# Expert results added straight into the output rows, with gates and token numbers carried in the expert rows

## Chip, cores, metric

One core of a Trainium2 chip. The metric is the device time of one execution in microseconds (us); the kernel before has a median of 1736.01 us over three runs (1728.48 to 1738.42). Layouts of inputs and output are made on the host and are not in it.

## The reference, cut to what matters

`T` is 2048 tokens (8 x 256) of width 512. An S4D-like generator makes `h`, a state-space mixer is added, and then a mixture of 32 experts with six per token, beside a shared expert:

```python
h = tok(x, ...)                               # (8, 256, 512)
h = h + mixer(layernorm(h), w_in, w_param, w_out)
h = h + ffn(layernorm(h), ...)

def ffn(xf, Wr, br, W1, W2, Ws1, Ws2):        # E=32, M=256, K=6
    s = sigmoid(xf @ Wr.T + br)
    idx = top6 of s inside the best 4 of 8 groups
    w = s[idx] / (sum of s[idx] + 1e-20) * 2.5
    acc = sum over e of gate[:, e] * (square(relu(xf @ W1[e].T)) @ W2[e].T)
    return square(relu(xf @ Ws1.T)) @ Ws2.T + acc
```

## The kernel before, in words

The order of all work is written out by hand, with semaphores; each engine has one program. `NT` is 16 token tiles of 128 rows.

**Main loop** (`iteration`, 16 times): token tile g is generated, projected and mixed, and one step later (g - 1) its feed-forward part follows. VectorE's `main_out` adds the output projection in bank 7 (TensorE L1217) to h (L830) and makes the second layer norm `xn2`. `route` (L840 to L882) finds the six experts and their gates, `place` (L888 to L898) the position of each row in its expert's list, `shared` (L902) adds the shared expert. POOL's `scatter` (L435) writes the normalised rows with six indirect DMAs to the experts' lists in DRAM (`expert_rows`), one per choice; SyncE's `store_h3` (L284) stores h plus shared expert to DRAM (`h_and_shared`). At the start SyncE fills the first 128 rows of each list with zeros (L289).

**Tables** (VectorE L943 to L969): from the counts per expert come the number of 128-row tiles per expert, the first list row of each tile and its first result row. The last tile of a list starts so that it ends with the list, and overlaps the one before.

**Expert loop**: one pass per tile, in order of experts; 108 tiles here. SyncE's `load_x` (L317) brings 128 list rows into a ring of four, VectorE copies them to `xs` (L976), TensorE transposes (L1052), multiplies by W1 (L1293), ScalarE squares the relu (L617, L619), TensorE multiplies by W2 into bank 3 (L1300), VectorE copies bank 3 to a ring of four (L985), SyncE's `store_y` (L324) stores it to `expert_results`. VectorE's order per tile is fixed:

```python
copy_x(tile + 1)
dve.wait_ge(y_free, tile + 1)
dve.wait_ge(y2_done, tile + 1)
dve.tensor_copy(y_ring[:, slot_of(tile)], bank[3][:, :]).then_inc(y_ready, 1)
```

TensorE transposes tile t + 1 between the two products of tile t. POOL loads the weights of expert e + 4 (1 MB, L465) once expert e is done; four experts' weights lie in SBUF.

**Combination** (after all expert tiles): for each token tile, POOL gathers six result rows per token with six indirect DMAs (L473), VectorE multiplies each by its gate and adds it to h plus shared (six operations, L1011), SyncE stores the tile in eight pieces (L346). Four buffers (`comb`) are in turn.

`wait_alone` (L45 to L50) is a wait on a register's value with an instruction of its own behind it; `Steps` links dependent operations of one engine by semaphore.

## Time and profile before

| | us |
|---|---|
| median of three runs | 1736.01 |
| profiled execution, device time | 1730.09 |
| its span, first to last instruction | 1728.5 |
| TensorE busy | 1438.4 (83%) |
| VectorE busy | 808.4 (47%) |
| ScalarE busy | 510.4 (30%) |
| POOL busy | 454.7 (26%) |

The mean granted TensorE clock is 0.941 of full speed. A timeline row gives start, duration (us), engine, line, operation, output and inputs, the number of instructions merged (x), and in brackets the engine's idle time before it and what ended it. PE is TensorE, PEld its weight loads, DVE VectorE, ACT ScalarE, SP SyncE; SPq and POOLq are their instruction queues. DMA landing times run from issue to completion.

### The profile page before, as it was taken

How to read it: one execution, taken by the hardware profiler on the slowest of the kernel's cores; microseconds unless marked ns; L12 is line 12 of the kernel's file. 1: busy time of each engine (PE TensorE's matmuls, PEld its weight loads, DVE VectorE, ACT ScalarE, POOL GpSimd, SP SyncE). 2: the span in 40 equal slices, each digit the busy share in tenths (PEclk: the TensorE clock that was granted, in tenths of full speed). 3: DMA queues.
4: the chain of work that ended last, by engine and by line, in shares of the span. 5: the costliest groups of instructions: out<-in, count | busy, mean ns of one | idle time of the engine just before them, and what ended most of it. 6: DMA issues, size and time to landing. Idle time of an engine off the chain costs nothing.

```text
span 1728.5 us, 35466 instructions
## 1 busy us (share of the span) xinstructions
PE 1438.4 (83%) x11154; PEld 1194.4 (69%) x11155; DVE 808.4 (47%) x2455; ACT 510.4 (30%) x1440; POOL 454.7 (26%) x535
## 2 busy tenths in 40 slices
PE   0699999999999999999999997799999888993000
PEld 0679889888988988988888895566666666662000
DVE  8545465456456455546544635222222222223675
ACT  0134224314313413422431440233333333331000
POOL 4231342343244134134224102000000000003775
PEclk9989999999999999999999998899999999997555
DMA  9300010010011011001001104355556565555886
GB/s 377 130 2 20 26 44 36 8 44 36 8 44 42 8 38 44 34 10 44 36 8 42 42 1 177 103 188 174 186 164 205 176 217 197 174 167 170 249 252 178
DMA packets 68732, 177.23 MB, mean 103 GB/s; under 512 B 10720, under 2 KB 12896, under 8 KB 63840
## 3 DMA queue, kind: packets, MB, share of 16 engines
q1 hardware_dynamic: 49312, 97.17, 16.3%
q0 software_dynamic: 19392, 79.71, 13.9%
q8 instruction: 15, 0.25, 0.1%
q14 instruction: 13, 0.11, 0.0%
HBM read 106.58 MB, written 70.25 MB: 102 GB/s over the span
## 4 chain that ended last, share of the span: by engine, by line
PE 59%; DVE 13%; DMA 8%; issue 8%; SPq 7%; POOL 5%; ACT 0%; DVEq 0%; POOLq 0%; ACTq 0%
PE bank L1066 28%; PE bank L1217 7%; PE bank L1300 4%; PE bank L1293 4%; DMA expert_results<-w_bx 4%; PE bank L1159 4%; DMA w_bx<-expert_rows 4%; PE bank L1121 3%; DVE gt L823 3%; POOL w_bx L473 3%; PE bank L1149 2%; PE bank L1052 2%; PE bank L1046 2%; SPq L324 2%; POOL w_r L473 1%
## 5 line engine op out<-in xcount | busy, mean ns | idle before, releaser
L985 DVE COPY w_bx<-bank 128x512 f32 x108 | 74.7, 692 | 339.1 <-PE bank L1300 310.5
L1066 PE MATMUL bank<-xT,w_bx 128*128 128x128 f32 x2048 | 232.1, 276 | 0.0
L1066 PEld LDWEIGHTS bank<-xT,w_bx 128*128 128x128 f32 x2048 | 230.8, 193 | 0.0
L429 POOL TENSOR_SCALAR_AFFINE_SELECT rd<-rd 128x512 f32<-128x512 f32 x64 | 40.6, 634 | 475.4 <-ACT rd L539 475.4
L1293 PEld LDWEIGHTS bank<-xT,w_bx 128*128 128x128 f32 x928 | 114.9, 197 | 48.7 <-issue 47.5
L617 ACT ACTIVATE us<-bank 128x128 f32<-128x128 f32 x216 | 59.9, 277 | 278.8 <-PE bank L1293 278.8
L435 POOL DMA_INDIRECT expert_rows<-xn,slot_now x96 | 94.7, 986 | 177.9 <-DVE macc L898 153.6
L503 ACT ACTIVATE bx<-bank 128x512 f32<-128x512 f32 x64 | 38.2, 597 | 327.9 <-PE bank L1066 327.9
L1217 PE MATMUL bank<-w_o,gt 128*128 128x512 f32 x256 | 117.5, 612 | 15.8 <-DVE gt L823 15.8
L1293 PE MATMUL bank<-xT,w_bx 128*128 128x128 f32 x928 | 117.8, 282 | 14.7 <-issue 14.0
L1066 PEld LDWEIGHTS bank<-xT,w_c 128*128 128x128 f32 x1024 | 116.8, 192 | 12.1 <-issue 12.1
L1293 PEld LDWEIGHTS bank<-xT,w_o 128*128 128x128 f32 x800 | 95.9, 192 | 40.2 <-issue 40.2
L1066 PE MATMUL bank<-xT,w_c 128*128 128x128 f32 x1024 | 122.5, 278 | 0.0
L1052 PE MATMUL bank<-ident,xn 128*128 128x128 f32 x564 | 88.2, 280 | 39.9 <-DVE xn L750 19.0
L1066 PE MATMUL bank<-xT,w_r 128*128 128x128 f32 x1024 | 118.2, 276 | 0.0
L1066 PEld LDWEIGHTS bank<-xT,w_r 128*128 128x128 f32 x1024 | 115.6, 192 | 0.0
L1217 PEld LDWEIGHTS bank<-w_o,gt 128*128 128x128 f32 x256 | 79.2, 315 | 47.2 <-DVE gt L823 19.5
L1300 PE MATMUL bank<-w_bx,us 128*128 128x512 f32 x232 | 111.0, 602 | 0.0
L1293 PE MATMUL bank<-xT,w_o 128*128 128x128 f32 x800 | 99.0, 277 | 10.8 <-issue 10.8
L1052 PEld LDWEIGHTS bank<-ident,xn 128*128 128x128 f32 x564 | 67.7, 145 | 51.6 <-DVE xn L750 20.7
L418 POOL TENSOR_TENSOR wd<-tp 64x512 f32<-64x512 f32 x64 | 96.0, 1500 | 4.4
L1300 PE MATMUL bank<-w_o,us 128*128 128x512 f32 x200 | 95.1, 598 | 0.0
(260 smaller groups left out, 2299.8 us busy)
## 6 DMA issues: line engine op xcount, KB each, us to landing
w_bx<-expert_rows SPq DMA_DIRECT2D x112, 256.0 KB, 2.7
expert_results<-w_bx SPq DMA_DIRECT2D x108, 256.0 KB, 2.0
w_bx<-in_experts POOLq DMA_DIRECT2D x14, 1024.0 KB, 6.0
w_o<-in_experts POOLq DMA_DIRECT2D x14, 1024.0 KB, 6.0
expert_rows<-x2T SPq DMA_DIRECT2D x32, 256.0 KB, 3.0
w_bx<-in_w_bx SPq DMA_DIRECT2D x1, 4096.0 KB, 14.7
h_and_shared<-h SPq DMA_DIRECT2D x16, 256.0 KB, 2.0
w_c<-in_w_c SPq DMA_DIRECT2D x1, 2048.0 KB, 19.0
```

The lines of the kernel that those rows point to most:

```text
L418: last = pool.tensor_tensor(wd[lanes, i, :, hh, :, :], V(0), V(1), op)
L435: pool.indirect_dma_start(out=lists, out_offset=bass.IndirectOffsetOnAxis(ap=slot_now[:, k:k + 1], axis=0), in_=xn2[:, :], in_offset=None) ...
L473: pool.indirect_dma_start(out=comb[par][:, D * k:D * k + D], out_offset=None, in_=results[0:NT * P * TOPK, :], in_offset=bass.IndirectOffs ...
L617: act.activation(hu[:, m, :], bank[m][:, 0:P], ACT.Relu).then_inc(relu_step, 1)
L823: last = tt(part, part, y, ALU.mult)
L985: dve.tensor_copy(y_ring[:, slot_of(tile)], bank[3][:, :]).then_inc(y_ready, 1)
L1052: mm = pe.transpose(dst[:, P * k:P * k + P], src(k), ident[:, :])
L1066: mm = pe.matmul(dst[:, P * m:P * m + P], w[:, k, cols + P * m:cols + P * m + P], xT[:, k, :], start=(k == 0), stop=(k == KT - 1))
L1159: mm = pe.matmul(bank[4 + k % 2][:, P * i:P * i + P], bx_ck[0:DS, ck, :], ct_ck[:, ck // 2, ck % 2, :], start=True, stop=True)
L1217: mm = pe.matmul(bank[7][:, :], gt[:, :, k], w_o[:, k, :], start=(k == 0), stop=(k == 7))
L1293: mm = pe.matmul(bank[m][:, 0:P], w1[par][:, k, P * m:P * m + P], xsT[:, k, :], start=(k == 0), stop=(k == KT - 1))
L1300: mm = pe.matmul(bank[3][:, :], hu[:, m, :], w2[par][:, m, :], start=(m == 0), stop=(m == 1))
```

## The change

Rows are now 560 columns (`ROW`): 512 of xn2, 32 gates (zero for experts not chosen), then the token's number. They are scattered and loaded as before. `h_and_shared` and `expert_results` go: `store_h3` writes h plus shared expert to the output itself, whose rows are now in order of token tile (the host reorders them), with 128 spare rows behind. In the expert loop VectorE takes from a tile's rows the gate of its own expert and the row number (a spare row for rows that belong to the tile before), multiplies bank 3 by the gate into one of two buffers `y_pair`, and POOL adds the 128 rows into the output with one indirect DMA (`compute_op=ALU.add`). The first add of an expert waits for all adds of earlier experts (`added_before`, two more table rows); adds of one expert don't wait for each other. A buffer is written again after its add has landed. The experts' weights are issued by SyncE, between x loads. Gathers, gate products and the output stores of the combination go.

```diff
+ROW = D + EXP + 16
+IDCOL = D + EXP
...
-        xn2 = sb("xn2", [P, D])
+        row = sb("row", [P, ROW])
+        xn2 = row[:, 0:D]
...
-        lists = nc.dram_tensor("expert_rows", [EXP * CAP, D], F32, kind="Internal").ap()
-        results = nc.dram_tensor("expert_results", [NT * P * TOPK + P, D], F32, kind="Internal").ap()
-        h3_dram = nc.dram_tensor("h_and_shared", [NT, P, D], F32, kind="Internal").ap()
+        lists = nc.dram_tensor("expert_rows", [EXP * CAP, ROW], F32, kind="Internal").ap()
+        sums_dram = t["out"]
+        out_tiles = sums_dram.rearrange("(g p) d -> g p d", p=P)
...
-        x_ring, y_ring = w_bx[:, 2, :], w_bx[:, 3, :]
-        xs, xsT, hu = xn[:, :], xT, us[:, 0:2, :]
-        CB = 4
-        comb = [w[:, :, :].rearrange("p k n -> p (k n)") for w in (w_c, w_r, w_bx[:, 0:2, :], w_bx[:, 2:4, :])]
+        x_ring = w_bx[:, 2:4, :].rearrange("p k n -> p (k n)")
+        y_pair = [w_c[:, i, 0:D] for i in range(2)]
+        xs, xsT, hu = row, xT, us[:, 0:2, :]
...
+        def added_before(engine, tile, par):
+            return engine.value_load(table[0:1, 1 + par, bass.ds(tile, 1)], min_val=16, max_val=16 * (P // 2 + 1))
...
-                sp.dma_start(tile_of(h3_dram, g), h2[:, :]).then_inc(s_h3, 16)
+                sp.dma_start(tile_of(out_tiles, g), h2[:, :]).then_inc(s_h3, 16)
...
-                             x2T[:, :, :].rearrange("p k t -> p (k t)")).then_inc(zeros_in, 16)
+                             row[:, :]).then_inc(zeros_in, 16)
+            sp.dma_start(out_tiles[NT], row[:, 0:D]).then_inc(s_h3, 16)
...
-            def store_y(tile):
-                row = result_row(sp, tile)
-                wait_alone(sp, y_ready, tile + 2, waited_sp)
-                wait_alone(sp, y_out, 16 * (tile + 1), waited_sp)
-                sp.dma_start(results[bass.ds(row, P), :], y_ring[:, slot_of(tile)]).then_inc(y_out, 16)
-                sp.sem_inc(y_free, 1)
...
+            def load_expert(four, par, more):
+                base, n = expert_of(sp, WB * four + par)
+                with sp.Fori(0, n) as i:
+                    load_x(base + i + RING)
+                if more:
+                    wait_alone(sp, y2_done, base + n, waited_sp)
+                    sp.dma_start(w_exp[par], t["experts"][bass.ds(WB * four + par + WB, 1)].rearrange("o p n -> (o p) n")
+                                 ).then_inc(w_in[par], 16)
...
-            with sp.Fori(0, tiles) as tile:
-                store_y(tile)
-                load_x(tile + RING)
...
-            with pool.Fori(0, EXP // WB - 1) as four:
-                for par in range(WB):
-                    e = WB * four + par
-                    base, n = expert_of(pool, e)
-                    wait_alone(pool, y_ready, base + n + 1, waited_pool)
-                    pool.dma_start(w_exp[par], t["experts"][bass.ds(e + WB, 1)].rearrange("o p n -> (o p) n")).then_inc(w_in[par], 16)
...
-            pool.wait_ge(rings_done, 1)
-            def gather(four, par):
-                wait_alone(pool, pick_ready, CB * four + par + 1, waited_pool)
-                for k in range(TOPK):
-                    pool.indirect_dma_start(out=comb[par][:, D * k:D * k + D], out_offset=None, in_=results[0:NT * P * TOPK, :],
...
+            pool.wait_ge(s_h3, 16 * (NT + 1))
+            def add_rows(par):
+                pool.indirect_dma_start(out=sums_dram, out_offset=bass.IndirectOffsetOnAxis(ap=add_to[par][:, 0:1], axis=0),
+                                        in_=y_pair[par], in_offset=None, compute_op=ALU.add).then_inc(added[par], 16)
+            pool.wait_ge(y_ready, 2)
+            add_rows(0)
+            pool.wait_ge(y_ready, 3)
+            pool.wait_ge(added[0], 16)
+            add_rows(1)
+            with pool.Fori(1, all_pairs(pool)) as pr:
+                for par in range(2):
+                    earlier = [added_before(pool, 2 * pr + par, i) for i in range(2)]
+                    wait_alone(pool, y_ready, 2 * pr + par + 2, waited_pool)
+                    for i in range(2):
+                        wait_alone(pool, added[i], earlier[i], waited_pool)
+                    add_rows(par)
+            for par in range(2):
+                wait_alone(pool, added[par], 16 * all_pairs(pool), waited_pool)
...
-                    dve.wait_ge(s_h3, 16 * g)
+                    dve.wait_ge(s_h3, 16 * g + 16)
...
+                else:
+                    dve.wait_ge(zeros_in, 16 * EXP)
+                    dve.wait_ge(s_h3, 16)
...
-                K(tt(oh[:, 1, :, :], oh[:, 0, :, :], s.unsqueeze(1).broadcast_to([P, TOPK, EXP]), ALU.mult))
-                K(dve.tensor_reduce(posf[:, 0:TOPK], oh[:, 1, :, :], AX.X, ALU.add))
-                K(dve.tensor_reduce(gsum[:, 0:1], posf[:, 0:TOPK], AX.X, ALU.add))
+                dve.wait_ge(mask_ready, g + 1)
+                K(tt(row[:, D:D + EXP], msk[:, :], s, ALU.mult))
+                K(dve.tensor_reduce(gsum[:, 0:1], row[:, D:D + EXP], AX.X, ALU.add))
                 K(ts_(gsum[:, 1:2], gsum[:, 0:1], 1e-20, None, ALU.add))
                 K(dve.reciprocal(gsum[:, 1:2], gsum[:, 1:2]))
-                ts_(gate[:, bass.ds(g, 1), 0:TOPK].rearrange("p a k -> p (a k)"), posf[:, 0:TOPK], gsum[:, 1:2], SCALE, ALU.mult, ALU.mult)
+                K(ts_(token[:, :], token[:, :], float(P), None, ALU.add))
+                dve.tensor_copy(row[:, IDCOL:IDCOL + 1], token[:, :])
+                ts_(row[:, D:D + EXP], row[:, D:D + EXP], gsum[:, 1:2], SCALE, ALU.mult, ALU.mult)
                 rs_.end()
...
+            of_all = tv[:, 704:704 + 5 * EXP].rearrange("p (a e) -> p a e", a=5)
...
+            B(ts_(pairs[:, 0:1], tiles[0:1, EXP - 1:EXP], 1.0, None, ALU.add))
+            B(ts_(pairs[:, 0:1], pairs[:, 0:1], 1, None, ALU.arith_shift_right))
...
+            B(ts_(of_all[:, 3, :], before, number[:, 0:1], -float(P), ALU.subtract, ALU.mult))
+            B(tt(start, of_all[:, 3, :], lists_of, ALU.min))
+            B(stt(of_all[:, 0, :], iota[:, :], float(CAP), start, ALU.mult, ALU.add))
+            B(dve.tensor_copy(of_all[:, 1, :], before))
+            B(dve.tensor_copy(of_all[:, 2, :], iota[:, :]))
+            B(tt(of_all[:, 3, :], of_all[:, 3, :], start, ALU.subtract))
+            B(tt(of_all[:, 4, :], rows, start, ALU.subtract))
+            B(tt(of_all, of_all, inside.unsqueeze(1).broadcast_to([P, 5, EXP]), ALU.mult))
+            B(dve.tensor_reduce(of_tile[:, 0:5], of_all, AX.X, ALU.add))
+            B(ts_(half_base[:, 0:1], of_tile[:, 1:2], 1.0, None, ALU.add))
+            B(dve.tensor_copy(half_base[:, 1:2], of_tile[:, 1:2]))
+            B(ts_(half_base[:, 0:2], half_base[:, 0:2], 1, None, ALU.arith_shift_right))
+            B(dve.tensor_copy(of_tile[:, 5:7], half_base[:, 0:2]))
+            B(ts_(of_tile[:, 5:7], of_tile[:, 5:7], 16.0, 16.0, ALU.mult, ALU.max))
+            spread = bx[:, 0:3 * P].rearrange("p (a t) -> p a t", a=3)
+            for k in range(3):
+                last = ts_(spread[:, k, :], ident[:, :], of_tile[:, 2 + k:3 + k], None, ALU.mult)
+            last.then_inc(first_rows_ready, 1)
             dve.wait_ge(turned, 1)
...
+            B(dve.tensor_copy(table[:, :, 0:P], bank[4][0:1, 0:3 * P].rearrange("p (a t) -> p a t", a=3)))
+            dve.memset(expert_at[:, P:], 0.0)
+            dve.memset(valid_at[:, P:], 0.0)
+            B(dve.tensor_copy(expert_at[:, 0:P], bank[5][:, 0:P]))
+            B(ts_(valid_at[:, 0:P], bank[5][:, P:2 * P], number[:, 0:1], None, ALU.is_le))
+            stt(valid_at[:, 0:P], bank[5][:, 2 * P:3 * P], number[:, 0:1], valid_at[:, 0:P], ALU.is_gt, ALU.mult).then_inc(table_ready, 1)
...
-                dve.tensor_copy(xs, x_ring[:, slot_of(tile)]).then_inc(xs_ready, 1)
+                dve.tensor_copy(xs[:, :], x_ring[:, slot_of(tile)]).then_inc(xs_ready, 1)
+                of_x(tile, par)
+            def of_x(tile, par):
+                meta.start(tile)
+                dve.wait_ge(xs_ready, tile + 1 + RING)
+                meta.link(stt(only[:, :], iota[:, :], expert_at[:, bass.ds(tile, 1)], xs[:, D:D + EXP], ALU.is_equal, ALU.mult,
+                              accum_out=own_gate[:, par:par + 1]))
+                meta.link(stt(own_row[:, par:par + 1], xs[:, IDCOL:IDCOL + 1], spare[:, 0:1], valid_at[:, bass.ds(tile, 1)],
+                              ALU.subtract, ALU.mult))
+                meta.end()
...
-            with dve.Fori(0, all_tiles(dve)) as tile:
-                copy_x(tile + 1)
-                dve.wait_ge(y_free, tile + 1)
-                dve.wait_ge(y2_done, tile + 1)
-                dve.tensor_copy(y_ring[:, slot_of(tile)], bank[3][:, :]).then_inc(y_ready, 1)
...
+            def two_tiles(pr, first=False):
+                for par in range(2):
+                    tile = 2 * pr + par
+                    copy_x(tile + 1, 1 - par)
+                    if not first:
+                        dve.wait_ge(added[par], 16 * pr)
+                    dve.wait_ge(y2_done, tile + 1)
+                    tt(add_to[par][:, 0:1], own_row[:, par:par + 1], spare[:, 0:1], ALU.add)
+                    ts_(y_pair[par], bank[3][:, :], own_gate[:, par:par + 1], None, ALU.mult).then_inc(y_ready, 1)
+            two_tiles(0, first=True)
+            with dve.Fori(1, all_pairs(dve)) as pr:
+                two_tiles(pr)
...
+            wait_alone(pe, y_ready, all_tiles(pe) + 1, waited_pe)
+            pe.sem_inc(y2_done, 1)
...
-    t["out"] = nc.dram_tensor("out_0", (NB, NH, D), F32, kind="ExternalOutput").ap()
+    t["out"] = nc.dram_tensor("out_0", (NT * P + P, D), F32, kind="ExternalOutput").ap()
...
-    return r.results[0]["out_0"]
+    rows = np.asarray(r.results[0]["out_0"])[:NT * P].reshape(NT, NB, NH // NT, D)
+    return np.ascontiguousarray(rows.transpose(1, 0, 2, 3).reshape(NB, NH, D))
...
```

VectorE in the expert loop, before (`xn` is `xs`, `bank` is bank 3 in L985):

```order
L975 REGISTER_ALU [waits x_tile_loaded]
L976 ISA [waits xs_transposed]
L976 COPY xn<-w_bx 128x512
L985 ISA [waits expert_y_done,y_slots_freed]
L985 COPY w_bx<-bank 128x512
```

and now, for one tile of the two in a pass (`row` is `xs`, `w_c` holds the two y buffers):

```order
L982 ISA [waits xs_transposed]
L982 COPY row<-w_bx 128x560
L988 REGISTER_ALU
L989 ISA [waits xs_ready]
L989 SCALAR_TENSOR_TENSOR only,own_gate<-iota,expert_at,row 128x32
L72 ISA
L991 REGISTER_ALU [waits meta_step]
L991 SCALAR_TENSOR_TENSOR own_row<-row,spare,valid_at 128x1
L72 REGISTER_ALU
L1005 REGISTER_ALU [waits meta_step]
L1007 TENSOR_TENSOR add_to<-own_row,spare 128x1 [waits expert_y_done,expert_y_added0]
L1008 TENSOR_SCALAR w_c<-bank,own_gate 128x512
```

Gate and row number stand between the copy of x and the eviction, and the eviction waits for the add that read its buffer.

POOL in the expert loop, before, for one expert (`w_bx` holds weights):

```order
L249 TENSOR_LOAD experts
L249 ISA x2
L250 ISA
L250 TENSOR_LOAD experts
L250 ISA x2
L48 ISA
L465 ISA [waits expert_y_ready]
L465 DMA w_bx<-in_experts 128x2048
```

and now, for one tile:

```order
L268 TENSOR_LOAD table
L268 ISA x3
L268 TENSOR_LOAD table
L268 ISA x2
L50 REGISTER_ALU
L445 DMA out<-w_c,add_to 2176x512 [waits expert_y_ready,expert_y_added0,expert_y_added1]
```

POOL's weight loads are gone; one add per tile stands there, behind the waits for earlier adds.

SyncE now, at the end of an expert's x loads:

```order
L321 DMA w_bx<-expert_rows 128x560
L325 REGISTER_ALU
L325 COMPARE_AND_BRANCH
L50 REGISTER_ALU
L329 ISA [waits expert_y_done]
L329 DMA w_bx<-in_experts 128x2048
```

The weights of expert e + 4 stand behind expert e's x loads and hold up the next ones; the y stores are gone.

## Rows read from the trace of the kernel before

**Rows 1.** Busy time by stretch: us, PE, PEld, DVE, ACT, POOL, PEclk, DMA share, GB/s

```profile
1092.00:1576.00 484.00, 443.12 (x2592) 324.71 (x2591) 121.80 (x219) 180.54 (x540) 14.88 (x28) 0.99 0.54 178
...
1576.00:1728.00 152.00, 0.00 (x0) 0.00 (x0) 92.13 (x173) 0.00 (x0) 104.65 (x96) 0.50 0.74 224
```

**Rows 2.** Chain of waits: start, us, what; a store, then two gathers

```profile
1410.33 4.74 DMA expert_results<-w_bx
...
1657.15 0.95 POOL w_r L473
1658.40 0.95 POOL w_r L473
```

**Rows 3.** Timeline at the edges of the combination

```profile
1574.24 0.69 DVE L985 COPY w_bx<-bank 128x512 f32 x1 [3.81 <-PE bank L1300]
...
1713.57 13.19 SPq L346 DMA_DIRECT2D out<-w_bx  x16
```

**Rows 4.** Timeline of one expert tile

```profile
1403.31 0.69 DVE L985 COPY w_bx<-bank 128x512 f32 x1 [2.70 <-PE bank L1300]
...
1404.02 0.43 DVE L976 COPY xn<-w_bx 128x512 f32 x1
...
1404.56 0.47 PEld L1052 LDWEIGHTS bank<-ident,xn 128*128 128x128 f32 x4
...
1407.25 0.69 DVE L985 COPY w_bx<-bank 128x512 f32 x1 [2.80 <-PE bank L1300]
```

**Rows 5.** Timeline where the expert changes

```profile
1318.83 0.69 DVE L985 COPY w_bx<-bank 128x512 f32 x1 [2.81 <-SPq L325]
...
1319.72 2.05 PE L1293 MATMUL bank<-xT,w_bx 128*128 128x128 f32 x16 [1.16 <-issue]
...
1324.19 0.69 DVE L985 COPY w_bx<-bank 128x512 f32 x1 [4.23 <-PE bank L1300]
```

**Rows 6.** Timeline of POOL in the expert stage: weight issues

```profile
1152.28 0.53 POOL L465 DMA_DIRECT2D w_o<-in_experts  x1 [3.92 <-DVE w_bx L985]
...
1408.70 0.53 POOL L465 DMA_DIRECT2D w_o<-in_experts  x1 [14.85 <-DVE w_bx L985]
```

**Rows 7.** Timeline of POOL in the main loop: last of six scatters, next operation

```profile
236.18 0.96 POOL L435 DMA_INDIRECT expert_rows<-xn,slot_now  x1 [0.30 <-issue]
239.54 0.29 POOL L402 TENSOR_TENSOR tp<-c_in,q 128x64 f32<-128x64 f32 x1 [2.40 <-DMA expert_rows<-xn,slot_now]
```

**Rows 8.** Landings, from the tile views: x loads, then y stores

```profile
DMA to landing us min/median/max: 2.4/2.7/6.6
...
DMA to landing us min/median/max: 2.0/2.0/7.0
```

**Rows 9.** DMA queues, 1092 to 1576 us: packets, MB, share of 16 engines

```profile
q1 hardware_dynamic: 31105, 56.64, 35.4%
q0 software_dynamic: 4032, 29.36, 18.2%
```

**Rows 10.** Timeline of the tables

```profile
1079.23 0.96 POOL L435 DMA_INDIRECT expert_rows<-xn,slot_now  x1 [0.30 <-issue]
1079.26 0.19 DVE L955 CAST experts<-tv 1x64 int32<-1x64 f32 x1
1079.48 0.19 DVE L956 TENSOR_TENSOR tv<-tv 128x32 f32<-128x32 f32 x1
...
1083.25 0.41 DVE L969 CAST table<-bank 1x256 int32<-1x256 f32 x1 [1.11 <-PE bank L1271]
```

**Rows 11.** Timeline: a scalar operation on 512 columns of SBUF

```profile
1059.84 0.55 DVE L750 TENSOR_SCALAR xn<-h,mv,rs 128x512 f32<-128x512 f32 x1
```

**Rows 12.** Output projection, L1217: ns min/median/max, first and last start; who waited

```profile
L1217 PE MATMUL bank<-w_o,gt x256: 592/592/1244, 119.9 to 1055.1; 128*128 128x512 f32 x128
...
  DVE h L830: 111.0, 16
```

**Rows 13.** Timeline of SyncE: the zero stores

```profile
30.85 25.76 SPq L289 DMA_DIRECT2D expert_rows<-x2T  x32
```

More of the change, by code:

```diff
@@ L355, in _ @@
-            for par in range(CB):
-                store_out(NT // CB - 1, par)
-            for par in range(CB):
-                sp.wait_ge(o_out[par], 16 * NB * NT // CB)
+            with sp.Fori(0, EXP // WB - 1) as four:
+                for par in range(WB):
+                    load_expert(four, par, True)
+            for par in range(WB):
+                load_expert(EXP // WB - 1, par, False)
+            wait_alone(sp, x_in, 16 * (all_tiles(sp) + RING + 1), waited_sp)
         @block.gpsimd
@@ L598, in _ @@
             iteration(0, first=True)
-            act.wait_ge(zeros_in, 16 * EXP)
             with act.Fori(1, NT - 1) as g:
@@ L950, in _ @@
             W = lambda k: tv[:, 512 + EXP * k:512 + EXP * (k + 1)]
-            before, tiles, rows, start, inside, both = W(0), W(1), W(2), W(4), W(5), tv[:, 768:768 + 2 * EXP]
-            B(dve.tensor_copy(tv[:, 512:512 + 4 * EXP], bank[5][:, 0:4 * EXP]))
-            dve.tensor_copy(behind[:, :], W(3))
+            before, tiles, rows, lists_of, start, inside = (W(k) for k in range(6))
+            of_all = tv[:, 704:704 + 5 * EXP].rearrange("p (a e) -> p a e", a=5)
+            B(dve.tensor_copy(tv[:, 512:512 + 3 * EXP], bank[5][:, 0:3 * EXP]))
@@ L961, in _ @@
-            B(ts_(start, before, number[:, 0:1], -float(P), ALU.subtract, ALU.mult))
-            B(tt(start, start, rows, ALU.min))
-            B(stt(both[:, 0:EXP], iota[:, :], float(CAP), start, ALU.mult, ALU.add))
-            B(tt(both[:, EXP:], start, W(3), ALU.add))
-            pair = both.rearrange("p (a e) -> p a e", a=2)
-            B(tt(pair, pair, inside.unsqueeze(1).broadcast_to([P, 2, EXP]), ALU.mult))
-            dve.tensor_reduce(first_rows[:, :], pair, AX.X, ALU.add).then_inc(first_rows_ready, 1)
@@ L1021, in wait_out @@
-            def wait_out(four, par):
-                if isinstance(four, int) and four == 0:
-                    return
-                dve.wait_ge(o_out[par], 16 * NB * four)
-            for par in range(CB):
-                picks(par, par)
-            for par in range(CB):
-                combine(0, par)
-            with dve.Fori(1, NT // CB - 1) as four:
-                for par in range(CB):
-                    combine(four, par)
-            for par in range(CB):
-                combine(NT // CB - 1, par, last=True)
+            dve.tensor_copy(xs[:, :], x_ring[:, 0:ROW]).then_inc(xs_ready, 1)
@@ L1269, in _ @@
             pe.wait_ge(first_rows_ready, 1)
-            for k in range(2):
-                mm = pe.matmul(bank[4][0:1, P * k:P * k + P], first_rows[:, k:k + 1], ident[:, :], start=True, stop=True)
-            mm.then_inc(turned, 1)
+            for k, column in enumerate((0, 5, 6)):
+                pe.matmul(bank[4][0:1, P * k:P * k + P], of_tile[:, column:column + 1], ident[:, :], start=True, stop=True)
+            pe.matmul(bank[5][:, 0:3 * P], ones[:, :], bx[:, 0:3 * P], start=True, stop=True).then_inc(turned, 1)
             def turn_x(tile):
```

118 lines of the change are left out of this document (31 added, 87 removed).

## The prediction

> **What bounds the kernel now.** I read the busy time by stretches first, then the chain of waits, then the timeline where the chain was thin. The stretches [rows 1] divide the end of the span in two. From 1092 to 1576 us TensorE is busy for 443 of 484 us: the 108 expert tiles. From 1576 to 1728 us TensorE does nothing; POOL is busy for 104.65 of 152 us and the 16 DMA engines for 0.74 of the time: the combination. The chain of waits [rows 2] runs there through POOL's indirect gathers, 1.25 us from one start to the next. The timeline [rows 3] sets the edges: the last expert result leaves its bank at 1574.24 + 0.69 = 1574.93 us, and the last stores end the span at 1728.5. So the combination costs 1728.5 - 1574.9 = **153.6 us**, with nothing of the experts beside it.
>
> In the expert stage I read one tile [rows 4]: two evictions in a row start 3.94 us apart. Behind the eviction VectorE copies the next x tile (ends 1404.45), and TensorE's transposing weight loads start at 1404.56. After the wake-up of some 0.05 us, only about 0.06 us of slack is left on that path. Where the expert changes [rows 5], two evictions stand 5.36 us apart. POOL issues an expert's weights at each change; where one expert has a single tile, it waits only 3.92 us between two such issues [rows 6]. The reference's inputs give lists of 7, 6, 1, 3, 5, 4, 3, 5, 5, 5, 3, 5, 1, 2, 4, 5, 2, 1, 4, 2, 1, 4, 2, 2, 3, 6, 3, 5, 5, 1, 2, 1 tiles: 108 tiles, 31 changes, six experts of one tile.
>
> **The change, part by part.** *The combination goes*: -153.6 us of span, 96 gathers, 96 multiply-adds and 128 stores.
>
> *The last add stands behind the last eviction.* POOL needs about 0.3 us to wake, then issues and waits for the landing. The nearest row is a scatter with plain writes [rows 7]: 0.96 us of issue, and POOL's next instruction starts 2.40 us after it, 3.4 us together. That is the lower end. An add must also read the destination. No row shows this, so I bound the extra. A whole tile load takes 2.7 us to land [rows 8]: the upper end. One more bare pass of a 256 KB tile over the engines is the lower end: queue q1 spent 35.4% of 484 us [rows 9] on 109 x loads and 108 y stores of that size, 0.79 us each. I take the middle, 1.75 us. An undisturbed add is then b = 0.96 + 2.40 + 1.75 = **5.1 us** (bounds 3.4, if the read were free, and 6.1), and the end costs 0.4 + 5.1 = **+5.5 us**.
>
> The Trainium skill ("Collectives: The Full Stack", on why ReduceScatter is half of AllGather) says that an adding DMA is slow because of two source reads per chunk, not because of the sum. By that rule alone the extra is one more pass, 0.79 us, b is 4.2 us, and nearly all stalls below vanish; the sum would be about 1605 us. No run here shows an add yet.
>
> *Adds beside expert weights.* At a change the new weights (1 MB; queue q0 spent 18.2% of 484 us on 28 of them [rows 9], 3.1 us each) are issued as soon as the old expert's last product is done, just ahead of that tile's add. The store that followed such an issue (1408.70 us [rows 6]) took 4.74 us to land [rows 2], the slowest 7.0 us [rows 8]. So a = 0.96 + 4.74 + 1.75 = **7.5 us** (bounds 3.4, an unhindered write, and 0.96 + 7.0 + 6.6 = 14.6, a slowest store and a slowest load [rows 8] end to end).
>
> *The new wait at each change.* An expert's first add must wait until all earlier adds have landed, since other experts add to the same output rows. There are only two y buffers: the third tile after the change may leave its bank only when that first add has landed. From the old expert's last eviction's end to the start of that third eviction there are 5.36 + 2 x 3.94 - 0.69 = 12.55 us. Needed are 0.3 + a + 0.3 + b + 0.1 = 13.3 us. VectorE stands still for 0.75 us, the x copy behind it too, and TensorE with it, since the slack is only 0.06 us: 31 x 0.75 = **+23 us**. A single-tile expert puts another a into the chain: 21.1 us needed against 12.55 + 5.36 = 17.9, thus 3.2, which is 2.4 more than counted; five of the six have work behind them: **+12 us**. Behind POOL's waits stand only later adds. Its own time per tile (an issue of 1.25 us [rows 2] and two loads from the table, for which I allow 1 us) fits in 3.94.
>
> *VectorE's work on the loop.* Per tile the path gains the row index before the eviction (small operations start 0.22 us apart where each waits for the one before [rows 10]; this one need not, I take half, 0.1), a multiply by the gate in place of a copy (in SBUF a scalar operation took 0.55 us [rows 11] against the copy's 0.43 [rows 4], so 0 to 0.12 more, I take 0.06), and 48 more columns of x (0.04): 0.2 us, less 0.06 of slack, for the 76 tiles that don't follow a change: 76 x 0.14 = **+11 us** (0 to 15). At a change TensorE waits for its expert's numbers anyway, 1.16 us [rows 5]. Gate and row extraction come behind the copy and in front of a wait of over 2 us: nothing.
>
> *The tables.* VectorE's chain of dependent small operations starts them 0.22 us apart [rows 10]. It gets 12 more links (2.6 us), two more 128-column diagonals (0.5), three matmuls' worth of wider PSUM (0.8) and four operations of about 0.3 behind them (1.2): **+5.1 us**. The last scatter [rows 10] was due to land at 1080.19 + 2.4 = 1082.6, just ahead of the table at 1083.25 + 0.41, so it hides nothing of this.
>
> *At nothing*: y stores and result-row loads leave SP; the weights move from POOL to SP and share q1 with the x loads. SP now waits for y2_done before them, about 2 us longer than for the x copy, and an x load may stand behind 3.1 us of weights; the ring is four tiles (16 us) ahead, which covers it; uncovered, x would come those 5 us late at a change. Expert rows grow by 9%: a scatter must land before the next norm, and VectorE stands idle before that norm anyway, 111 us in 16 times, for the output projection [rows 12]. The routing's few saved operations only lengthen that same wait. Zeroing ends its issues at 30.85 + 25.76 = 56.6 us [rows 13]; the new wait for it stands behind the first output projection, which starts at 119.9 [rows 12]. Uncovered, either would cost its landing, some 3 us, once or per iteration.
>
> **The sum.** 1574.9 + 5.5 + 5.1 + 23 + 12 + 11 = 1632.5 us of span; the profiled execution took 1.6 us more than its span (1730.1 against 1728.5), so 1634.1, which is 96 less. The median of the runs shown, 1736.0, lies 5.9 above the profiled one; against it the forecast is **1640 us**.
>
> **The rivals.** *A: the adds hide wholly.* If the extra is one bare pass of 0.79 us, b is 4.2, a 6.5 and the need 11.4 us, under 12.55. For it speaks that the engines are busy only 0.54 of the stage [rows 1]; the add's two passes make it (2 x 0.79 + 0.86 + 0.82) / 4.47 = 0.73. Then 1574.9 + 4.6 + 5.1 + 5 to 11, and 1.6 + 5.9 for the basis: about 1597 to 1603 us. (This is the case that the Trainium skill's sentence above describes.)
>
> *B: the adds cost about 1.5 us more each than I take* (a 9, b 6.6, need 16.3). Then 3.75 us per change, 116 us, and 5 x 4 more at single tiles: 1632.5 - 35 + 136 + 7.5 = 1741 us, **slower**. It is one mechanism: the serial pair of adds at each change. It decides from a + b = 15.4 us on, where 31 x 3.55 and the single tiles eat the 132 us that the other terms leave; I take 12.6. For it speaks that the slowest store and load are far longer than the median [rows 8] and that the weights come first at each change; against it that it needs both adds to be long, while the second starts after the weights have landed.
>
> *C: the DMA engines become the bound.* If an add takes four passes instead of two, a tile needs 4 x 0.79 + 0.86 + 0.82 = 4.8 us of engines in a 4.47 us period: 108 x 0.4 = 43 us more than A, and longer landings: about 1670 us.
>
> *D: the change doesn't do what it says*, for instance because all adds pile up behind the experts. Two buffers forbid it: at most two are open at the last eviction.
>
> **Chances.** My forecast and its surroundings (1610 to 1660) 0.42; A 0.25; C or a half-way B (1660 to 1715) 0.18; beyond that up to no change 0.04; B 0.11; D under 0.01. Two measurements of this kernel differ by up to 0.5% without cause, 9 us, so "same" is 1727 to 1745. Faster 0.86, same 0.03, slower 0.11. The range takes in A and most of C: 1594 to 1710 us.
>
> **What would show it.** Right: no gathers, TensorE active to a few us before the end; under the expert loop VectorE's eviction waits for DMA of the output at changes of expert, most at single tiles; POOL's add lands 4 to 6 us after its issue away from weights, 6 to 9 beside them; evictions in an expert 4.05 to 4.1 us apart; DMA share about 0.7 in the stage; the tables 5 us later. Wrong: landings over 8 us everywhere (then B), or VectorE never waiting for an add (then A), or a drop of the granted clock in the expert stage, which is 0.99 now [rows 1] and which I leave at that.

## The result, and the profile after

| | before | after |
|---|---|---|
| median of the runs beside each other, us | 1734.78 (1728.48 to 1738.42, 4 runs) | 1664.74 (1662.63 to 1666.37, 4 runs) |
| profiled execution, us | 1730.09 | 1662.63 |
| its span, us | 1728.5 | 1660.8 |

The ratio is 0.960, 95% interval [0.957, 0.963]: faster by 4%. The forecast was 1640 us, in a range of 1594 to 1710; on its own basis (the profiled execution) it said 1634.1, and 1662.6 came, 28.5 more.

The stretches of after answer to [rows 1] (columns as there). The expert stage is longer than before, and only 13.9 us follow the last eviction (to 1646.92).

```profile
1117.00:1647.00 530.00, 451.36 (x2592) 326.02 (x2592) 179.50 (x648) 184.98 (x541) 168.84 (x107) 0.98 0.74 168
1647.00:1660.80 13.80, 0.00 (x0) 0.00 (x0) 0.00 (x0) 0.00 (x0) 1.55 (x1) 0.63 0.16 20
```

Events that both traces have divide the difference of the spans, 67.7 us, completely: the last scale of a norm in the main loop (1059.84 us before [rows 11], 1080.67 after), the first eviction of an expert tile (1098.30 and 1123.91), the last one's start (1574.24 [rows 3] and 1646.18) and the end.

| part | before | after | change | forecast |
|---|---|---|---|---|
| main loop, to the last norm scale | 1059.8 | 1080.7 | +20.8 | 0 |
| tables, to the first eviction | 38.5 | 43.2 | +4.8 | +5.1 |
| 107 distances between expert evictions | 475.9 | 522.3 | +46.3 | +46 (23 + 12 + 11) |
| end, from the last eviction's start | 154.3 | 14.6 | -139.6 | -148.1 (-153.6 + 5.5) |

**The expert stage.** These are the waits of two engines in it (engine, line, who ended the wait: us in total, times, longest). VectorE stands 189.5 us for a landed add, and POOL for an earlier expert's add 151.6 us:

```profile
DVE add_to L1007 <- DMA out<-w_c,add_to: 189.5, 54, 8.9
DVE add_to L1007 <- PE bank L1278: 130.5, 54, 4.4
DVE row L982 <- DMA w_bx<-expert_rows: 2.1, 1, 2.1
...
POOL out L445 <- DVE w_c L1008: 207.3, 54, 24.0
POOL out L445 <- DMA out<-w_c,add_to: 151.6, 30, 9.9
```

The timeline shows how it goes at a change of expert. The old expert's weights are replaced at 1566.89. The eviction of its last tile had started at 1565.89, and that of the next expert's first tile starts at 1570.78. The latter's add may be issued only at 1575.93. The second tile's eviction, at 1575.13, had to wait for the add of 1567.63, and before the third, at 1581.23, VectorE has stood 4.25 us for the add of 1575.93; and TensorE's transposing weight loads wait for the x copy behind it:

```profile
1565.89 0.74 DVE L1008 TENSOR_SCALAR w_c<-bank,own_gate 128x512 f32<-128x512 f32 x1
...
1566.89 0.35 SPq L329 DMA_DIRECT2D w_bx<-in_experts  x1
1567.63 1.56 POOL L445 DMA_INDIRECT out<-w_c,add_to  x1 [2.35 <-DVE w_c L1008]
...
1570.78 0.74 DVE L1008 TENSOR_SCALAR w_c<-bank,own_gate 128x512 f32<-128x512 f32 x1
...
1575.13 0.74 DVE L1008 TENSOR_SCALAR w_c<-bank,own_gate 128x512 f32<-128x512 f32 x1
...
1575.93 1.74 POOL L445 DMA_INDIRECT out<-w_c,add_to  x1 [6.74 <-DVE w_c L1008]
...
1581.23 0.16 DVE L1007 TENSOR_TENSOR add_to<-own_row,spare 128x1 uint32<-128x1 f32 x1 [4.25 <-DMA out<-w_c,add_to]
...
1582.46 0.42 PEld L1030 LDWEIGHTS bank<-ident,row 128*128 128x128 f32 x4 [1.30 <-DVE row L982]
```

The chain of waits has the landings of these two adds (start, us):

```profile
1567.63 7.40 DMA out<-w_c,add_to
1575.93 5.22 DMA out<-w_c,add_to
```

(The 6.74 us in front of 1575.93 are put down to VectorE, whose multiply was over long before; the wait ended with the landing at 1575.03.) The mean distance from the eviction before, by the tile's place in its expert, was 5.34 us for the first tile (5.00 before), 4.63 for the second (4.55), **5.73 for the third (4.19)**, 4.06 and 4.15 for the fourth and fifth (3.98 and 3.94). The worst are at experts of one or two tiles: 10.84 and 9.73 us at two with a single tile, 10.25 at one with two.

**The adds** in numbers: POOL's issue takes 1.56 us. From the start of the issue to the landing, by the semaphore's updates in the trace, the median was 4.9 us for adds inside an expert, 7.0 for an expert's last add, which goes beside the weights, and 5.1 for its first. I had taken b = 5.1 and a = 7.5. From the end of the eviction to the issue POOL needed 1.0 us where nothing held it, at least 0.8, not 0.3.

**The end.** The last eviction, the last add, and then an instruction that I had not reckoned with, POOL's drain at the program's end (POOLq is POOL's sequencer):

```profile
1646.18 0.74 DVE L1008 TENSOR_SCALAR w_c<-bank,own_gate 128x512 f32<-128x512 f32 x1
1648.71 1.55 POOL L445 DMA_INDIRECT out<-w_c,add_to  x1 [4.11 <-DMA out<-w_c,add_to]
```

```profile
L80 POOLq DRAIN  x1: 6482/6482/6482, 1653.7 to 1653.7; - x1
```

**The main loop** should have been untouched, and is 20.8 us longer. The scale of the norm into xn (duration in ns min/median/max) took 546 ns in the median before; now, the same instruction:

```profile
L732 DVE TENSOR_SCALAR xn<-h_new,mv,rs x16: 546/1181/1186, 61.0 to 1007.2; 128x512 f32<-128x512 f32 x16
```

The timeline of one iteration, first before, then after, shows a neighbour. Before, VectorE's scale starts 0.20 us ahead of POOL's 128x512 product; after, 0.18 us behind it:

```profile
365.79 0.55 DVE L750 TENSOR_SCALAR xn<-h_new,mv,rs 128x512 f32<-128x512 f32 x1
365.99 1.27 POOL L413 TENSOR_TENSOR tp<-w,z 128x512 f32<-128x512 f32 x1 [0.26 <-POOL w L407]
```

```profile
365.73 1.08 POOL L395 TENSOR_TENSOR tp<-w,z 128x512 f32<-128x512 f32 x1 [0.26 <-POOL w L389]
365.91 1.18 DVE L732 TENSOR_SCALAR xn<-h_new,mv,rs 128x512 f32<-128x512 f32 x1
```

The same holds in 12 iterations of either trace. One suspect for POOL's earlier start stands in VectorE's order. POOL's scatter waits for the operation on macc. Before, two small copies stood between slot_now and macc, 0.48 us from start to start; after, 0.20 us:

```profile
414.52 0.17 DVE L894 SCALAR_TENSOR_TENSOR slot_now<-tixf,posf 128x6 uint32<-128x6 f32 x1
414.81 0.17 DVE L896 COPY chosen<-tixf 128x6 f32 x1
414.92 0.17 DVE L897 COPY place_in<-posf 128x6 f32 x1
415.00 0.18 DVE L898 TENSOR_TENSOR macc<-macc,msk 128x32 f32<-128x32 f32 x1
```

```profile
415.29 0.17 DVE L881 SCALAR_TENSOR_TENSOR slot_now<-tixf,posf 128x6 uint32<-128x6 f32 x1
415.49 0.19 DVE L883 TENSOR_TENSOR macc<-macc,msk 128x32 f32<-128x32 f32 x1
```

The scale is on the path, and TensorE waits longer for the gated result (gt) ahead of the output projection. A steady iteration takes 62.97 us in place of 62.07 where the granted clock stays at 1.00, and 64.66 in seven iterations in which it falls to its lower level (0.5, that is 1.2 GHz) during that projection, which then takes 8.96 us in place of 7.26. The group of the output projection (busy us, mean ns, idle before it), before and after:

```profile
L1217 PE MATMUL bank<-w_o,gt 128*128 128x512 f32 x256 | 117.5, 612 | 15.8 <-DVE gt L823 15.8
```

```profile
L1195 PE MATMUL bank<-w_o,gt 128*128 128x512 f32 x256 | 129.3, 663 | 26.6 <-DVE gt L805 26.6
```

### The profile page after: what moved, and what is told of

Read it like the earlier page. It is cut to its first block, busy times and chain, and to the rows that moved or that the text cites. A ratio compares the mean times of both kernels' runs of the same rounds, so it can differ in the third digit from the quotient of the medians.

```text
span 1660.8 us, 35548 instructions
## 1 busy us (share of the span) xinstructions
PE 1459.9 (88%) x11156; PEld 1196.8 (72%) x11157; DVE 782.5 (47%) x2715; ACT 514.6 (31%) x1440; POOL 507.2 (31%) x521
## 4 chain that ended last, share of the span: by engine, by line
PE 57%; DMA 23%; DVE 14%; issue 4%; SPq 2%; POOLq 0%; ACT 0%; POOL 0%; DVEq 0%; ACTq 0%
PE bank L1044 29%; DMA w_bx<-expert_rows 14%; DMA out<-w_c,add_to 8%; PE bank L1195 8%; PE bank L1137 4%; PE bank L1099 4%; DVE gt L805 3%; PE bank L1278 2%; PE bank L1127 2%; PE bank L1024 2%; PE bank L1271 2%; PE bank L1030 1%; DVE ct L793 1%; PE bank L1117 1%; DVE xn L732 1%
## 5 line engine op out<-in xcount | busy, mean ns | idle before, releaser
L445 POOL DMA_INDIRECT out<-w_c,add_to x108 | 170.4, 1578 | 378.4 <-DVE w_c L1008 207.3
L1007 DVE TENSOR_TENSOR add_to<-own_row,spare 128x1 uint32<-128x1 f32 x108 | 17.3, 160 | 320.0 <-DMA out<-w_c,add_to 189.5
L1195 PE MATMUL bank<-w_o,gt 128*128 128x512 f32 x256 | 129.3, 663 | 26.6 <-DVE gt L805 26.6
L417 POOL DMA_INDIRECT expert_rows<-row,slot_now x96 | 96.0, 1000 | 174.2 <-DVE macc L883 149.8
L1030 PE MATMUL bank<-ident,row 128*128 128x128 f32 x500 | 79.9, 283 | 68.0 <-DVE row L982 56.2
L1044 PEld LDWEIGHTS bank<-xT,w_c 128*128 128x128 f32 x1024 | 116.8, 192 | 12.1 <-issue 12.1
L1030 PEld LDWEIGHTS bank<-ident,row 128*128 128x128 f32 x500 | 57.5, 144 | 78.3 <-DVE row L982 64.2
## 6 DMA issues: line engine op xcount, KB each, us to landing
w_bx<-in_w_bx SPq DMA_DIRECT2D x1, 4096.0 KB, 14.6
```

What stands on the lines that cost most here:

```text
L417: pool.indirect_dma_start(out=lists, out_offset=bass.IndirectOffsetOnAxis(ap=slot_now[:, k:k + 1], axis=0), in_=row[:, :], in_offset=None) ...
L445: pool.indirect_dma_start(out=sums_dram, out_offset=bass.IndirectOffsetOnAxis(ap=add_to[par][:, 0:1], axis=0), in_=y_pair[par], in_offset= ...
L1030: mm = pe.transpose(dst[:, P * k:P * k + P], src(k), ident[:, :])
L1044: mm = pe.matmul(dst[:, P * m:P * m + P], w[:, k, cols + P * m:cols + P * m + P], xT[:, k, :], start=(k == 0), stop=(k == KT - 1))
L1195: mm = pe.matmul(bank[7][:, :], gt[:, :, k], w_o[:, k, :], start=(k == 0), stop=(k == 7))
```

## The experiments

My theory of the main loop (phase): the missing 0.28 us on VectorE let POOL start earlier, and its product then falls on the norm's scale. Rivals: the wider scattered rows, and the reworked gate sum. Of the expert stage: with two buffers, an expert's last add and the next one's first stand one behind the other, and the third eviction waits for both. Rivals: adds too slow by themselves, or transfers that the DMA engines can't carry.

Each ratio is to runs of the kernel before that were taken beside the experiment; their median was 1730.48 us for the two on copies, four buffers and the final waits, and 1731.50 for the rest. After was taken beside a median of 1734.78, so a difference of an experiment to after's 1664.74 is uncertain by some 4 us.

**The two copies put back** (after as the base):

```
                 rs_.end()
+                dve.tensor_copy(chosen[:, 0:4], tixf[:, 1, 0:4])
+                dve.tensor_copy(chosen[:, 4:8], posf[:, 0:4])
                 tt(macc[:, :], macc[:, :], msk[:, :], ALU.add).then_inc(slot_ready, 1)
```

> The changed kernel with two 128x4 copies put back on VectorE, ahead of the operation that tells POOL that the slots are ready (the changed kernel had dropped two such copies of 128x6; here they go to a scratch tile and serve nothing). The main loop of the changed kernel ends 20.8 us later than before. Theory (phase): without the copies POOL runs some 0.26 us earlier in each iteration, so that one of its 128x512 operations falls on VectorE's scale of the norm (546 ns before, 1181 after), and the late gate makes TensorE wait. Then with the copies the scale is back at about 0.55 us, the loop ends 17 to 21 us earlier, and the time is 1643 to 1648 us. Rival 1 (wider rows): the 9% longer scattered rows slow the loop; then nothing changes, 1664 us. Rival 2: the reworked gate sum of the routing does it; again 1664 us.

Measured: 1637.03 us, ratio to before 0.944 [0.939, 0.948], 27.7 us less than after, by *adding* two operations, and 6 us below what I expected. The last norm scale is at 1058.28 us, 22.4 earlier than in after, all steady iterations are back at 62.07 us, and the scale is

```profile
L733 DVE TENSOR_SCALAR xn<-h_new,mv,rs x16: 545/545/547, 60.8 to 984.8; 128x512 f32<-128x512 f32 x16
```

In no steady iteration does the granted clock fall during the output projection. Wider rows and the gate sum are both still there: both rivals fall.

**The same the other way round**, in the kernel before:

```
                 rs_.end()
+                tt(macc[:, :], macc[:, :], msk[:, :], ALU.add).then_inc(slot_ready, 1)
                 dve.tensor_copy(chosen[:, bass.ds(g, 1), 0:TOPK].rearrange("p a k -> p (a k)"), tixf[:, 1, 0:TOPK])
                 dve.tensor_copy(place_in[:, bass.ds(g, 1), 0:TOPK].rearrange("p a k -> p (a k)"), posf[:, 0:TOPK])
-                tt(macc[:, :], macc[:, :], msk[:, :], ALU.add).then_inc(slot_ready, 1)
```

> The kernel before, with only the order of three VectorE operations changed: the one that tells POOL that the slots are ready stands ahead of the two small copies (chosen, place_in) in place of behind them. Theory (phase): POOL is some 0.2 us earlier, the scale of the norm goes from 0.55 to about 1.18 us, the main loop gets up to 20 us longer and the time goes from 1735 to 1745 to 1755 us, though nothing was added. Rivals (wider rows, the routing's gate sum): neither is in this kernel, so it stays at 1735 us or gets slightly faster.

Measured: 1750.91 us, ratio 1.009 [1.006, 1.012]: slower by 0.9%, by an order alone that lets an engine go *earlier*. The last norm scale is at 1082.68 us (+22.8), eight projections of the steady loop take 8.96 us in place of 7.26, and the collision is there:

```profile
367.10 1.08 POOL L413 TENSOR_TENSOR tp<-w,z 128x512 f32<-128x512 f32 x1 [0.26 <-POOL w L407]
367.28 1.18 DVE L750 TENSOR_SCALAR xn<-h_new,mv,rs 128x512 f32<-128x512 f32 x1
```

**Four y buffers** (after as the base):

```
-        y_pair = [w_c[:, i, 0:D] for i in range(2)]
+        y_quad = [w_c[:, i, 0:D] for i in range(4)]
...
-        added = [sem(f"expert_y_added{i}") for i in range(2)]
+        added = [sem(f"expert_y_added{i}") for i in range(4)]
...
+                    before = tiles_before(pool, 4 * qd + i)
+                    wait_alone(pool, y_ready, 4 * qd + i + 2, waited_pool)
+                    for k in range(4):
+                        wait_alone(pool, added[k], ((before + 3 - k) // 4) * 16, waited_pool)
+                    add_rows(i)
```

> The changed kernel with four y buffers, four row-index tiles and four counts of landed adds in place of two; the table of tiles gets one row less. Theory (serial pair of adds with two buffers): VectorE's stalls at the third tile after a change of expert and at single-tile experts vanish; the third tile's mean distance goes from 5.73 us towards the 4.19 before, single-tile experts from about 10 us to under 6, and the time falls by 35 to 45 us to 1620 to 1630 us, of which 1 us is the shorter table chain. Rival (DMA engines or POOL are the bound: loads of x and weights come late because of the adds): the distances stay, TensorE waits for x or weights in place of VectorE for the adds, and the time stays above 1655 us.

Measured: 1616.15 us, ratio 0.931 [0.927, 0.935], 48.6 less than after. The mean distance is 4.44 us, as before the change (4.45), the third tile's 4.16; single-tile experts take 4.8 to 5.5. VectorE's wait for adds is all but gone, and x tiles are what is late next:

```profile
DVE add_to L1002 <- PE bank L1273: 241.9, 106, 4.5
DVE row L977 <- DMA w_bx<-expert_rows: 21.6, 20, 3.0
DVE add_to L1002 <- DMA out<-w_c,add_to: 6.6, 2, 4.1
```

So four buffers give back all that the stage had lost: (4.88 - 4.44) x 107 = 47 us. An add inside an expert is as slow as in after (5.1 us) and the DMA share is 0.81 (1119 to 1601 us), higher than in after; neither bounds the stage. Room for y is not all that changed, though: an expert's last add landed in 5.2 us, not 7.0. SyncE issues the weights 3.0 us behind that add here (median), and 1.7 us ahead of it in after.

**The final waits on SP** (after as the base; the two lines move from POOL's end to SP's):

```
             for par in range(2):
-                wait_alone(pool, added[par], 16 * all_pairs(pool), waited_pool)
+                wait_alone(sp, added[par], 16 * all_pairs(sp), waited_sp)
```

> The changed kernel with the two final waits for landed adds moved from POOL to SP, so that POOL has nothing to do after it has issued the last add. POOL's closing drain takes 6.48 us behind the landing of the last add. Theory (the drain is a fixed piece of work of POOL's): it now runs beside the landing and the time falls by 3 to 5 us. Rival (the drain waits for the transfers themselves, or its length counts from the landing): nothing changes.

Measured: 1661.33 us (1647.54 to 1664.21), ratio 0.956 [0.950, 0.961] against after's 0.960 [0.957, 0.963]: the times don't tell them apart. The trace does: the drain now starts right with the last issue (1650.72) and takes 9.26 us in place of 6.48, so that the span ends 9.4 us after the last issue's start, where it ended 12.1 us after it in the changed kernel. The drain is neither a fixed piece that hides nor a wait that counts only from the landing (1653.64 in after); 2.7 us went between the last issue and the end.

```profile
L80 POOLq DRAIN  x1: 9257/9257/9257, 1650.6 to 1650.6; - x1
```

**A write for the add** (after as the base; `compute_op=ALU.add` dropped):

> The changed kernel with the scattered addition replaced by a scattered plain write of the same rows; the sum over a token's experts is left out. It measures what the add's read costs. By the prediction's sum a write takes 3.4 us from issue to landing against 5.1 for an add, and the third tile after a change, 5.73 us behind the second now, falls back to 4.2 to 4.5; the stage's mean distance from 4.88 to about 4.55 us. Rival (the issue on POOL and the wake-ups make the length, not the read): issue to landing stays at 4.9 us or more, and the distances stay.

Measured: 1600.23 us in one run. From issue to landing 3.25 us in the median over all, 2.7 inside an expert, against 5.28 and 4.9 with addition: the extra is 2.0 to 2.2 us, where I had 1.75. 0.6 of it is POOL's own issue, 955 ns in place of 1578 (groups of after and of this run):

```profile
L445 POOL DMA_INDIRECT out<-w_c,add_to x108 | 170.4, 1578 | 378.4 <-DVE w_c L1008 207.3 <-DMA out<-w_c,add_to 151.6 <-issue 19.5
```

```profile
L445 POOL DMA_INDIRECT out<-w_c,add_to x108 | 103.1, 955 | 382.8 <-DVE w_c L1008 206.8 <-DMA out<-w_c,add_to 167.7 <-issue 8.3
```

The queue's share of the 16 engines (packets, MB, share; after over 533 us, then this run over 470 us) gives 0.376 x 533 / 107 = 1.87 us of engines for an add and 0.155 x 470 / 107 = 0.68 for a write, with nearly twice the packets for an add at the same MB:

```profile
q0 software_dynamic: 15408, 28.06, 37.6%
```

```profile
q0 software_dynamic: 8595, 28.20, 15.5%
```

The stalls are gone (mean distance 4.30 us, where I expected 4.55; third tile 4.00). Two buffers suffice for writes.

The distances add up to 459.8 us, 16 *less* than before the change (475.9). What differs are VectorE's waits for x, first before, then in this run (TensorE idled 14.0 us for that copy before, 0.3 us here):

```profile
DVE xn L976 <- DMA w_bx<-expert_rows: 20.4, 15, 3.0
```

```profile
DVE row L982 <- DMA w_bx<-expert_rows: 2.2, 1, 2.2
```

Before, SyncE stood 32.9 us in 18 times for the landing of a y store, between its x loads. That this is what made x late was not tested by itself.

The last write landed 2.70 us after its issue, the last add of the changed kernel 4.93; yet the drain took 8.9 us here and 6.5 there, so that it ended 11.7 and 11.5 us after that issue. Its end went with the issue, not with the landing.

**Small weights** (after as the base):

```
-                    sp.dma_start(w_exp[par], t["experts"][bass.ds(WB * four + par + WB, 1)].rearrange("o p n -> (o p) n")
+                    sp.dma_start(w_exp[par][:, 0:256], t["experts"][bass.ds(WB * four + par + WB, 1)].rearrange("o p n -> (o p) n")[:, 0:256]
```

> The changed kernel loading 256 of 2048 columns of each expert's weights inside the expert loop (128 KB in place of 1 MB; the other columns keep the weights of an earlier expert, so seven eighths of the weights of 28 experts are left out). It asks whether the weights make the last add of an expert slow. Theory (they do): the last add of an expert lands in 4.9 us like the others in place of 7.0, the pair of adds at a change then needs 1.0 + 4.9 + 1.0 + 4.9 = 11.8 us against the 12.55 there are, the third tile's distance falls from 5.73 us to 4.2 to 4.5 and long waits at single-tile experts go from about 10 us to 6 to 7. Rival (adds are slow at a change for another reason, for instance that they touch rows of all lists): the last add keeps 6.5 us or more and the stalls stay.

Measured: 1604.03 us in one run. An expert's last add lands in 4.8 us (median; 7.0 in after), the mean distance is 4.34, the third tile's 4.29, the worst single-tile expert 5.78. The adds themselves are as slow as in after (4.9). Either a quicker last add or one more pair of buffers removes most of the stall: the two adds in a row miss the time there is by little.

**Three edits together**: four buffers, the two copies, the final waits on SP.

> Three edits together on the changed kernel: four y buffers, the two small VectorE copies back in the main loop, the final waits on SP. If their effects add up (four buffers -48 us, copies -27, final waits -3 at most, from 1664 us), the time is 1586 to 1592 us: the loop's last norm scale near 1058 us, the expert tiles 4.44 us apart. If the gain of the four buffers partly came from the kernel's later start of the stage (another phase against the transfers), it stays above 1600 us.

Measured: 1585.76 us (1580.84 to 1588.73), ratio to before 0.916 [0.911, 0.921]: the best version here, and the effects add up. Mean distance 4.38 us, granted clock 0.984.

**A ring of seven x tiles on top** (`RING = 7`):

> As the one before, with seven x buffers in place of four. With four y buffers VectorE waited 21.6 us in 20 times for x tiles, and TensorE 12.8 us of it. Theory (an x load stands behind 1 MB of weights on SP's queue, and SP, which waits for each landing, cannot catch up with four tiles of lead): VectorE's waits for x go to a few us and the time falls by 8 to 20 us more. Rival (TensorE at a change waits for weights or for its expert's numbers): no change within 4 us.

Measured: 1599.90 us, ratio 0.926 [0.921, 0.930], 14 us *slower* than with four, where I had expected 8 to 20 less. VectorE waits for x 26.9 us in 23 times, more than with four (19.3 in 16), so lead was not what x lacked. About 6 us lie in the stage (107 distances of 4.43 in place of 4.38), some 7 behind the last eviction, where SP still loads three more tiles that nobody uses: the last is issued at 1589.8 us and lands at 1592.5, and SP's final waits last until 1595.4. The weights also come later, 15.0 us behind an expert's last add in the median (2.8 with four x tiles). Why x came no earlier in the stage stays open; the likely place, not tested, is SP itself, which issues each x load only when the one before has landed.

## Why the prediction was right or wrong

**The sum as recorded is 1 us too high.** Its terms give 1574.9 + 5.5 + 5.1 + 23 + 12 + 11 = 1631.5 us of span, not 1632.5, and so 1633.1 on the basis of the profiled execution, 29.5 us below what came.

**The combination and the tables: right.** The gathers, multiply-adds and stores went with their whole 153.6 us. The tables were forecast at +5.1 us and came to 4.8.

**"At nothing ... the routing's few saved operations only lengthen that same wait": wrong, and the largest miss, +20.8 us.** I had asked what the saved operations give back, found that nothing waits for it, and priced them at zero. But POOL waits for macc, and goes earlier by what was saved. The step looked at the path that VectorE itself is on and not at the engine that it releases. Both experiments on order show it: copies back, 22.4 us of loop gone; macc ahead in the old kernel, 22.8 us of loop more. Of the two ways in which it costs, 0.9 us per iteration is the longer scale and the path behind it; 1.7 more is the output projection at a lower granted clock, in seven of the iterations. All six traces with the collision have 7 to 9 such projections in the steady loop, the four without it none.

**The adds themselves: sizes right, one neighbour wrong.** a (7.0, taken 7.5), b (5.1 as first add, taken 5.1) and the extra over a plain write (2.0, taken 1.75) hold. The wake-up of POOL, 0.3, measured 1.0 (0.9 behind the landing at 1575.03), and it counts twice in the pair: needed are 1.0 + 7.0 + 1.0 + 5.1 + 0.1 = 14.2 us against 12.55, so 1.65 per change and not 0.75. The measured excess at the 20 third tiles is 5.73 - 4.19 = 1.54. There are 20 (19 behind a change), not 31: I had charged a third tile to each change, though a short expert hands its stall to the next one's first tile (+0.34 in 31).

**VectorE's work on the loop, +11: not there.** An undisturbed tile still takes 3.94 us. The write variant's rows show why: the row index (0.16) and the multiply overlap, 0.08 from start to start, and the x copy starts 0.66 behind the multiply, where it stood 0.71 behind the old copy [rows 4]. VectorE also starts sooner: counted from the start of TensorE's next product, its first operation comes 0.27 us later, where the old copy came 0.43 later. The x copy ends at 1184.09 and TensorE's transposing weight loads start 0.23 us later; in [rows 4] it was 0.11. The slack has grown. The first row is from the kernel before, the others from the write variant.

```profile
1402.88 1.95 PE L1293 MATMUL bank<-xT,w_o 128*128 128x128 f32 x16
```

```profile
1182.64 1.95 PE L1271 MATMUL bank<-xT,w_o 128*128 128x128 f32 x16
...
1182.91 0.16 DVE L1007 TENSOR_TENSOR add_to<-own_row,spare 128x1 uint32<-128x1 f32 x1 [3.00 <-PE bank L1278]
1182.99 0.74 DVE L1008 TENSOR_SCALAR w_c<-bank,own_gate 128x512 f32<-128x512 f32 x1
1183.65 0.44 DVE L982 COPY row<-w_bx 128x560 f32 x1
...
1184.32 0.47 PEld L1030 LDWEIGHTS bank<-ident,row 128*128 128x128 f32 x4
```

**So the 46 us of the stage came out by luck.** *At nothing*, "y stores and result-row loads leave SP" missed the waits for x that went: by the write variant (one run) against before, 16 us less. The stalls for adds are then 522.3 - 459.8 = 62.5 us by the same run, not 23 + 12 = 35. Eleven too many on VectorE and 16 not credited hide 27 too few in the stalls. Four buffers give back 47 of these 62; x waits of 21.6 us stand in their stage again.

**The end, +5.5: measured 13.9** from the last eviction's end. The landing of the last add was right (4.93 us from its issue). Missing were the wait for the add before (the issue came 1.8 us after the eviction), and POOL's drain, 6.5 us, which before lay under the combination's last work. Together with the loop: 20.8 + 8.4 = 29, which is the miss. In the kernel before, that drain was over at 1722.98 us, 9.1 us after POOL's last gather was issued, and SP's stores landed until 1728.0.

**The rivals.** A (adds hide wholly) is what the write variant does; its one bare pass of 0.79 us for the extra measured 1.2 us of engines and 2.0 to the landing. The sentence of the Trainium skill ("Collectives: The Full Stack", why ReduceScatter is half of AllGather) names the second read as the cause. No run here separates the read from the sum; the packets agree in kind (144 against 80 per tile), but twice the traffic understates it here: 1.87 against 0.68 us. B needed a + b = 15.4; 12.1 came. C asked whether the engines bound the stage: at a share of 0.81 in the four-buffer kernels they don't, for their tiles come as fast as before the change. The granted clock in the stage stayed near 1 (0.98).

## What to carry to other kernels

An operation that is taken away moves every engine that waits behind it, also to a worse place: follow the semaphore to who is released, and look which large operations of two engines lie within a few tenths of a microsecond of each other; then test the phase by putting a dummy in. Where results leave by a read-modify-write that must be ordered, compare the longest serial pair of landings (two adds and two wake-ups, 14 us here) with the time until the buffer is wanted again (12.55 us with two, 3.94 more with each further one). Only two and four buffers were run; by this estimate three cover a plain change (14.2 us against 16.5), and a single-tile expert hardly (another 8 us needed, 5.4 us more there). And when a forecast of a stage comes true, take the stage apart all the same: here it was three errors that cancelled. At the program's end, add what each engine does when its last transfer is out.

## What the runs showed of the hardware

**VectorE and POOL hold each other up on 128x512 operations in SBUF, and the one that starts later pays.** When the scale started first (0.20 us ahead), it took 0.55 us and POOL's product 1.27; when the product started first (0.18 us ahead), it took 1.08 and the scale 1.18. POOL's next product, started at 366.77 us while the scale still ran, took 1.25 in place of 1.06 before:

```profile
367.22 1.06 POOL L414 TENSOR_TENSOR tp<-w,z 128x512 f32<-128x512 f32 x1
```

```profile
366.77 1.25 POOL L396 TENSOR_TENSOR tp<-w,z 128x512 f32<-128x512 f32 x1
```

The Trainium skill ("SBUF — State Buffer", section "SBUF: two separate sides") says that the two engines share a pair of ports, locked for a whole instruction by whichever starts first, while the other fully blocks; on VectorE's side this holds for an instruction in a two-port mode or with two inputs in SBUF. Whether the scale ran in such a mode no row shows. The order of who pays agrees; the length less so: blocked to the product's end at 366.81 us and then run in full, the scale would have ended at 367.36, and it ended at 367.09.

**The collision costs more than itself.** 0.64 us on one instruction made an iteration 0.9 us longer at a full clock, and 2.6 us longer where the clock fell during the projection that it had delayed.

**An indirect add costs POOL more to issue than an indirect write**, 1.56 against 0.96 us, and takes 2.0 us more from issue to landing. **A drain on POOL behind its last indirect transfer** ended 11.5 us after that issue with an add and 11.7 with a write, where POOL had waited for the landing first, and 9.2 after it where POOL had not. It lasted 6.5, 8.9 and 9.3 us.
